# Products of no use on TensorE in two gaps, and one more mixing stream on TensorE

### Which function is being tuned?

```python
x_norm = x * jax.lax.rsqrt(jnp.mean(x * x, axis=-1, keepdims=True) + RMS_EPS)
H_res_logits = (x_norm @ W_res.T).reshape(B, T, n, n) + H_res_base
H_pre_logits = x_norm @ W_pre.T + H_pre_base
H_post_logits = x_norm @ W_post.T + H_post_base
H_res = sinkhorn_log(H_res_logits)          # 50 turns, rows and columns in alternation
H_res = (1.0 - g) * I + g * H_res
x_pre = jnp.einsum('btnc,btn->btc', x_streams, softmax(H_pre_logits))
y = x_pre @ W_branch
x_mixed = jnp.einsum('btij,btjc->btic', H_res, x_streams)
return x_mixed + y[..., None, :] * softmax(H_post_logits)[..., None]
```

### What was edited?

Two runs of matrix products whose result nobody reads are put into TensorE's queue: 16 of them between the logits of tile 0 and the transposes of tile 1, and 26 ahead of the mixing, released by VectorE when five turns of the balancing are left. All four streams of tile 1 are now mixed by TensorE, so VectorE mixes four streams instead of five and adds four from PSUM instead of three.

```diff
-ON_PE = 3
+ON_PE = 4
 BALANCE_ASK = 7
+WARM = (16, 26)
...
+            def keep_warm(bank, count):
+
+                for _ in range(count):
+                    pe.matmul(ps[bank][:, 0:C], corner[:], mod_parts[:, 0, 0:C], start=True, stop=True)
+
             pe.wait_ge(s["ffn_in"], 16 * 3)
             for tt in range(MT):
+                if tt:
+                    keep_warm(0, WARM[0])
                 pe.wait_ge(s["h2_done"], tt + 1)
...
             pe.wait_ge(s["x1_done"], MT)
+            pe.wait_ge(s["near_end"], 1)
+            keep_warm(5, WARM[1])
             for i in range(ON_PE):
                 for j in range(S):
                     pe.wait_ge(s["mix_diag"], S * i + j + 1)
...
                 for turn in range(turns):
+                    if r == 2 and turn == turns - 5:
+                        dve.memset(rs0, 0.0).then_inc(s["near_end"], 1)
                     balance(ask if turn == turns - 1 else None)
```

More of the change, by code:

```diff
@@ L201, in build @@
             pre_diag pre_turned pre_ev branch_mm y_scaled x1_done mix_diag mix_mm out_ready out_st ccb_done
-            act_own pool_own dve_own corner_done dt_read parts_ready sum_mm hc_ready acc_done y_copied w_high w_split hT_high hT_split""".split()
+            act_own pool_own dve_own corner_done dt_read parts_ready near_end sum_mm hc_ready acc_done y_copied w_high w_split hT_high hT_split""".split()
         s = {n: ctx.enter_context(nc.semaphore(n)) for n in names}
```

### What did one profiled run look like?

The page is one execution under the profiler, slowest core; times in us unless marked ns, Lnnn a source line. Parts: engine busy times, 40 slices in busy tenths (PEclk is TensorE's granted clock), DMA queues, the critical chain, the costliest instruction groups (busy, mean ns, idle before and its releaser), DMA issues. The chain is left out here.

```text
span 630.0 us, 6453 instructions; the slowest of 8 cores (624.6 to 630.0 us)
## 1 busy us (share of the span) xinstructions
PE 461.5 (73%) x1866; PEld 288.6 (46%) x1866; DVE 521.0 (83%) x1153; ACT 335.9 (53%) x546; POOL 380.6 (60%) x169
## 2 busy tenths in 40 slices
PE   2489799999899797996789987783687788340004
PEld 0367477775656455554465542343343344340003
DVE  3687754433899698998799999999999979699997
ACT  2312322226789899889789799884444411230002
POOL 0636533201999787897699997997787700097000
PEclk9999899998899798999799998986899999575557
DMA  7998512101623221345258267581244210000001
GB/s 197 330 316 240 186 46 97 67 1 52 184 84 84 85 84 67 85 124 177 50 201 264 66 221 283 206 262 53 67 151 134 82 52 0 0 2 1 1 1 67
DMA packets 25238, 73.47 MB, mean 117 GB/s; under 512 B 4003, under 2 KB 4643, under 8 KB 24116
## 3 DMA queue, kind: packets, MB, share of 16 engines
q1 hardware_dynamic: 25204, 73.07, 36.2%
HBM read 71.98 MB, written 1.08 MB: 116 GB/s over the span
## 5 line engine op out<-in xcount | busy, mean ns | idle before, releaser
L902 POOL TENSOR_TENSOR vy<-u_sb,bbc 128x1024 f32<-128x1024 f32 x128 | 303.2, 2400 | 80.1 <-DVE hring L1037 41.7
L1037 DVE TENSOR_TENSOR_SCAN hring<-bank_pair,vy 128x512 f32<-128x512 f32 x256 | 292.9, 1202 | 20.9 <-ACT bank_pair L768 9.1
L768 ACT ACTIVATE bank_pair<-dt_sb,alog 128x512 f32<-128x512 f32 x256 | 177.3, 693 | 67.2 <-DVE hring L1037 65.5
L494 PE MATMUL bank<-idn,hring 128*128 128x128 f32 x512 | 75.1, 294 | 58.3 <-DVE hring L1037 58.0
L494 PEld LDWEIGHTS bank<-idn,hring 128*128 128x128 f32 x512 | 60.7, 149 | 96.4 <-DVE hring L1037 92.3
L399 PE MATMUL bank<-hT_part,w_parts 128*128 128x512 f32 x384 | 98.7, 412 | 5.4 <-POOL hT_part L881 4.4
L508 PE MATMUL bank<-tmp,idn 128*128 128x512 f32 x192 | 96.8, 629 | 2.2 <-DVE zth L1056 2.2
L399 PEld LDWEIGHTS bank<-hT_part,w_parts 128*128 128x128 f32 x384 | 73.1, 192 | 28.3 <-issue 6.1
L874 POOL TENSOR_TENSOR w_parts<-wring,w_parts 128x1024 fp32r<-128x1024 f32 x16 | 38.5, 2418 | 55.4 <-DVE w_parts L972 34.6
L744 ACT ACTIVATE tmp<-bank,ccm 128x512 f32<-128x512 f32 x96 | 65.1, 678 | 6.0 <-PE bank L494 6.0
L575 PE MATMUL bank<-wring,z_sb 128*128 128x512 f32 x128 | 57.7, 598 | 1.7 <-DVE z_sb L1076 1.7
(11 more groups left out here) (153 smaller groups left out, 514.8 us busy)
## 6 DMA issues: line engine op xcount, KB each, us to landing
wring<-in_w_in SPq DMA_DIRECT2D x32, 512.0 KB, 4.8
wring<-in_w_mod SPq DMA_DIRECT2D x32, 512.0 KB, 6.1
bbc<-b_rows SPq DMA_DIRECT2D x63, 256.0 KB, 3.9
dt_sb<-in_w_mod_cols SPq DMA_DIRECT2D x8, 1024.0 KB, 14.7
wring<-in_w_out SPq DMA_DIRECT2D x16, 512.0 KB, 3.4
vy<-in_x SPq DMA_DIRECT2D x4, 512.0 KB, 9.5
u_sb<-in_x SPq DMA_DIRECT2D x1, 1024.0 KB, 9.5
out_y<-hT SPq DMA_DIRECT2D x2, 512.0 KB, 3.0
```

What stands on the lines that cost most here:

```text
L494: mm = pe.transpose(ps[4 + tt][:, j * P:(j + 1) * P], hring[:, (GK * step + j) % HR, M0 + tt * P:M0 + (tt + 1) * P], idn[:])
L768: act.activation(ps[6 + i % 2][:], dt_sb[:, kt, :], ACT.Exp, scale=alog[:, kt, n:n + 1]).then_inc(s["da_ready"], 1)
L902: pool.tensor_tensor(vy[:, i % VR:i % VR + 2], u_sb[:, kt % UR:kt % UR + 2], b, ALU.mult).then_inc(s["v_ready"], 1)
L1037: dve.tensor_tensor_scan(hring[:, i % HR], ps[6 + i % 2][:], vslot(i), 0.0, ALU.mult, ALU.add).then_inc(s["scan_done"], 1)
```

### What were the times without the change?

| | |
|---|---|
| time, median of 3 runs | 633.66 us (633.3 to 633.69) |
| profiled execution | 631.78 us, span of its slowest core 630.0 us |
| spans of the eight cores | 624.6 to 630.0 us |
| VectorE busy | 521.0 us (83%) |
| TensorE busy | 461.5 us (73%) |
| ScalarE busy | 335.9 us (53%) |
| GpSimd busy | 380.6 us (60%) |
| mean granted TensorE clock, slowest core | 0.890 |

### What was expected?

Near both places a chain through VectorE was taken to bound the kernel, with TensorE only having to be in time. 633.7 + 0.7 + 3.9 - 0.5 = 637.8 us, stated as 637.6 us, range 635.4 to 639.4.

### Did it help?

The kernel now needs 0.99% more time.

The kernel after takes 639.21 us (median of 6 runs, 636.76 to 642.51); the kernel before took 633.67 us beside it (633.08 to 634.91). The ratio is 1.0099, with a 95% interval of 1.0069 to 1.0129: the change costs 4.4 to 8.2 us. The profiled execution took 637.72 us against 631.78 us; the spans of its cores are 629.3 to 635.9 us.

A forecast was written before the change was run, and what follows sets the result against it.

The forecast's parts named there:

- the first place: Between tile 0's logits and tile 1's transposes: 16 products take 7.0 us, transposes start 3.0 us late; plus 0.7 us.
- Price of a product: On TensorE: two records a product, about 0.22 us a record at full clock, 0.44 us at half clock.
- Second place: Ahead of the mixing: 26 products take 13.2 us, until 622.4, and delay the last addition; plus 3.9 us.
- the stores give 0.5 us back: At the kernel's end: the first store leaves long before the second, so about 0.5 us comes back.
- The rival: Ahead of the mixing: 26 products done by 617.8, last addition 0.8 us earlier, kernel about 632.9 us; faster given 0.05.

### Why was the prediction right in direction and a little short in size?

The prediction said that the kernel becomes slower, by 3.9 us, because the products of no use are still in TensorE's in-order queue when the useful ones are wanted. It is slower by 5.5 us between the medians and by 6.3 us by the ratio. 637.6 us had been forecast, with 639.4 us as the upper bound; the median is 639.21 us, but the time by the ratio, 633.66 x 1.0099 = 639.9 us, lies just outside. The mechanism was right; the step that failed is the price of the 16 products in the first place, put at plus 0.7 us with the full clock for all of them. It measured 2.1 us on the mean of the cores and 4.0 us on the slowest.

**The main cause is TensorE's queue.** The 26 products ahead of the mixing took 14.1 us on the slowest core and had 7.9 us before VectorE's first mixing step; the mixing on TensorE began 6.0 us after that step instead of 0.5 us. In a kernel with these 26 products and the fourth stream, but without the 16, that stretch from VectorE's first mixing step to the last addition was 13.2 us; with the same products released six turns (7.6 us) earlier and nothing else changed it fell to 8.9 and 8.7 us (before: 9.0 us), and the whole kernel took the time of the kernel before (ratio 1.0000, 0.9979 to 1.0021). VectorE's balancing stage did not move in any kernel (73.8 to 73.9 us), so TensorE's work beside it costs these steps of VectorE nothing that shows.

**Price of a product, right at full clock.** I took 0.22 us a record, two records a product. 32 records at full clock took 7.15 us, which is 0.22 us each.

**Second place, nearly right.** I forecast 13.2 us for the products and 3.9 us more until the last addition ends; measured were 13.4 to 14.1 us and 4.2 us on the mean of the cores. The products were a little longer because the clock rose 4.0 to 5.3 us after their start instead of the 3.5 us that I took from the mixing of the kernel before. Part of the 4.2 us does not need the products: with the fourth stream alone the stretch is already 1.4 us longer, because TensorE starts the mixing at half clock and took 9.5 us for four streams on one core, longer than VectorE's 6.4 us. The forecast that the stores give 0.5 us back was right: the stretch behind the last addition fell from 3.71 to 3.10 us, as one store leaves 5 us ahead of the other instead of 0.7 us.

**First place, the term that was mis-sized.** "Sixteen products are 32 records, 7.0 us at full clock", and from it plus 0.7 us. (Its own figures, transposes 3.0 us late and 2.1 us saved on them and the logits, give 0.9 us; the slip is small beside the rest.) On two cores of eight the products took 7.15 us and the copy of tile 1's logits came 0.6 us later, close to the forecast. On five the clock was at half for 3.3 to 3.4 us of them, they took 8.8 us, and it was 2.3 us later; on the slowest core it had fallen before they began, they took 10.1 us, and it was 4.0 us later. The mean is 2.1 us. With the 16 products alone the same two kinds of core appear (12.1 and 13.8 us in place of 11.5 us), so it is this place by itself. I had read that the clock stood at 1.00 when the products would begin and took that for their whole length. It holds for the slowest core of the kernel before, where the clock stood at 1.00 until 2.0 us after tile 0's logits. Other cores of the same profiled execution showed the danger before the change was made: on two of them the clock fell while TensorE was still at work on those logits. On core 6 they took 2.55 instead of 1.97 us, after a wait of only 0.55 us (its timeline, then its window of TensorE: us, busy with records, granted clock, DMA share, GB/s):

```profile
525.41 1.06 PE L615 MATMUL bank<-idn,hT 128*128 128x128 f32 x8 [0.29 <-issue]
527.02 2.55 PE L620 MATMUL bank_pair<-wlg,dt_sb 128*128 128x24 f32 x16 [0.55 <-ACT dt_sb L829]
```

```profile
528.00:529.00 1.00, 1.00 (x8) 0.61 0.00 0
```

So the products are not what brings the fall; they meet it. The Trainium skill, "TensorE: Matmul & The Clock Gate", section "What's actually happening", says that the window in which TensorE's activity is judged runs freely and doesn't start anew with the kernel, so that the point of a change varies. The trace agrees as far as it goes, with 7.15, 8.8 and 10.1 us for the same instructions on cores of one execution.

**The slowest core sets the time.** I summed one likely case. The stretch from tile 0's logits to the end had a spread of 0.3 us before (97.9 to 98.2 us) and has 3.6 us after (102.3 to 105.9 us), so the slowest of eight is drawn from a wide spread; how much of the time this makes was not measured by itself. The mean of the cores grew by 5.65 us: first place 2.1, end 4.2, stores -0.6, where the prediction's sum had 0.7, 3.9 and -0.5. So of the 2.3 us between 637.6 us and 639.9 us, the first place makes 1.4 us and the end 0.3 us; the rest is not shown to belong to any stage.

**The rival was real, but not here.** I named as the other side that the 26 products end before the mixing. With the release six turns earlier they do. On nine of 16 cores (two profiled executions) the last addition then ended 8.1 us after VectorE's first mixing step, 0.9 us sooner than before, where I had reckoned with 0.8 us. On the other seven the full clock was lost again behind the gap between the products and the mixing, and it ended after 9.8 us, 0.7 us later than before. The stages together are 0.7 to 0.9 us shorter than before, of which the stores make 0.6 us, and no gain shows in the time. Nine products in the first place instead of 16, with nothing changed at the end, brought the copy of tile 1's logits 0.7 us sooner instead of 2.1 us later: they took 5.8 us where TensorE's gap is 4.06 us, and the faster transposes and logits behind them gave back more than that overhang.

### What carries over to other kernels?

Work that is meant to keep an in-order engine's clock up should end before the useful work is wanted, or overhang it by less than the faster clock gives back: compare its length, at the clock that it will really find, with the gap, and read that clock on every core of the trace and not on the slowest alone. What it can win is bounded by the useful work's loss at half clock (here 2.4 us of 9.5 us for four streams, and only the part on the critical path), and what it can cost is its whole overhang. Released by a marker on another engine, its place is as important as its size: with four streams on TensorE, 26 products released five turns before the end cost 2.8 us in the stages over none, and released eleven turns before the end they won 1.5 to 1.7 us over none.

### What did the runs show of the hardware?

- On six of the eight cores of the kernel after the granted clock fell from 1.00 to 0.50 while TensorE was at work: by the shares of the windows of one microsecond between 0.9 us before and 0.9 us after the start of the 16 products. What stood ahead of the products were transposes of 128 columns (1.1 us), a wait of 0.6 us, and 16 records of 24 columns (2.0 us). In the kernel with nine products it fell on all eight cores, between 0.1 us before and 0.7 us after their start. In the kernel before, which has no such products, it fell on two cores (1 and 6) while TensorE worked on the same 16 records, 1.7 and 1.2 us after their start, and on the other six 0.3 to 2.6 us after their end, in the idle gap. The Trainium skill, "TensorE: Matmul & The Clock Gate", section "Why this matters for your kernels", speaks of idle gaps between bursts as what lowers the clock; here no gap ahead of the fall was longer than 0.6 us, so idle gaps are not the only thing to look for. What brings the fall stays open: no run changed the work that stands ahead of it.
- With 26 products released eleven turns before the end, the clock fell 0.7 to 1.4 us into the mixing on the seven cores on which TensorE had stood idle for 2.65 to 3.01 us before it, and stayed at 1.00 through the mixing on the nine with 1.59 to 2.60 us. They are also the cores on which the clock had risen soonest (2.9 to 3.6 us after the first product, 3.7 to 5.8 us on the nine), so the runs do not tell which of the two decides.
- After the long idle time (42 us) the clock came to 1.00 some 2.9 us after the first record on one core and 5.6 us after it on another, in one execution of the kernel with the earlier release. The same 52 records took 12.88 us on the first and 14.22 us on the second.
